# New orders of the steps on five engines in layer 0 and layer one, and attention's products with the value rows in two halves

**Profiler page.** How to read it: one execution, slowest core, us unless ns; L and a number is a source line. 1 busy time by engine, 2 the same in 40 slices (tenths; PEclk the granted TensorE clock), 3 DMA queues, 4 the chain that set the end, 5 groups by cost and what they waited for, 6 DMA issues and landing times.

```text
span 604.5 us, 18659 instructions
## 1 busy us (share of the span) xinstructions
PE 540.7 (89%) x5842; PEld 463.5 (77%) x5853; DVE 398.0 (66%) x1440; ACT 374.2 (62%) x799; POOL 296.7 (49%) x308
## 2 busy tenths in 40 slices
PE   7888888688999979898999998998989789999991
PEld 3555665466999958687888887887778779999991
DVE  6987888983433313366786876869776646668882
ACT  2367777885666523465655666466786577888870
POOL 1366777744000048440285736366476574555541
PEclk9989999889999989999999999999999899999996
DMA  8922999122333211020534202033322122236364
GB/s 281 377 53 96 399 401 389 54 75 81 108 102 103 81 35 45 23 53 3 181 82 162 71 20 59 17 80 77 77 65 60 51 81 72 72 90 195 88 192 135
DMA packets 75774, 70.81 MB, mean 117 GB/s; under 512 B 26802, under 2 KB 63012, under 8 KB 75300
## 3 DMA queue, kind: packets, MB, share of 16 engines
q1 hardware_dynamic: 67968, 55.34, 29.5%
q0 software_dynamic: 6400, 13.19, 6.7%
q10 hardware_dynamic: 1316, 1.15, 0.6%
HBM read 30.19 MB, written 39.46 MB: 115 GB/s over the span
## 4 chain that ended last, share of the span: by engine, by line
PE 44%; issue 6%; DVE 5%; POOL 5%; ACT 1%; DMA 1%; DVEq 1%; ACTq 0%; POOLq 0%
PE u_py L1721 7%; PE u_py L1883 6%; PE u_pz L1864 6%; PE u_pg L1864 3%; PE u_pf L1883 3%; PE u_pg L1764 2%; PE u_pz L1710 2%; PE u_pz L1712 2%; PE u_pz L1711 2%; PE u_pg L1772 2%; POOL rows_dram L1571 1%; PE u_pg L1786 1%; POOL u_eo_ew L1534 1%; PE u_pe L1736 1%; PE u_pf L1742 1%
## 5 line engine op out<-in xcount | busy, mean ns | idle before, releaser
L1581 POOL DMA_INDIRECT y_dram<-u_hh,v_to x71 | 68.1, 960 | 59.8 <-DVE u_hh L2657 47.9
L1571 POOL DMA_INDIRECT rows_dram<-u_row,u_slots x64 | 62.8, 982 | 46.8 <-DVE u_slots L2527 30.3
L1721 PE MATMUL u_py<-cwo,u_hh 128*128 128x128 f32 x512 | 68.4, 280 | 2.6 <-issue 1.7
L1721 PEld LDWEIGHTS u_py<-cwo,u_hh 128*128 128x128 f32 x512 | 63.5, 193 | 7.4 <-issue 4.4
L1883 PE MATMUL u_py<-w,v_h 128*128 x384 | 52.4, 279 | 7.3 <-DVE u_hh L2657 4.0
L2109 ACT ACTIVATE u_hh<-u_pz 128x512 f32<-128x512 f32 x64 | 37.9, 595 | 29.0 <-PE u_pz L1712 25.0
L1864 PE MATMUL u_pz<-v_xT,v_held 128*128 128x128 f32 x384 | 52.7, 283 | 3.2 <-DVE v_h L2637 2.6
L1883 PEld LDWEIGHTS u_py<-w,v_h 128*128 128x128 f32 x384 | 46.6, 191 | 10.0 <-issue 9.9
L2182 ACT ACTIVATE v_held<-w 128x512 f32 x71 | 44.9, 633 | 12.1 <-PE u_pz L1864 3.8
L1864 PEld LDWEIGHTS u_pz<-v_xT,v_held 128*128 128x128 f32 x384 | 48.1, 197 | 4.4 <-issue 3.1
L2189 ACT ACTIVATE v_h<-u_pz,p_bT 128x128 f32<-128x128 f32 x124 | 36.4, 366 | 11.9 <-PE u_pz L1864 10.6
(11 more groups left out here) (386 smaller groups left out, 1494.4 us busy)
## 6 DMA issues: line engine op xcount, KB each, us to landing
rows_dram<-zero SPq DMA_DIRECT2D x1, 17160.0 KB
v_x<-rows_dram SPq DMA_DIRECT2D x71, 65.0 KB
w<-in_mw SPq DMA_DIRECT2D x2, 2048.0 KB
cwt<-in_cw SPq DMA_DIRECT2D x1, 2560.0 KB
xs_dram<-zero SPq DMA_DIRECT2D x1, 2240.0 KB, 12.6
e_xs<-xs_dram SPq DMA_DIRECT2D x35, 64.0 KB, 1.9
eo_dram<-e_y SPq DMA_DIRECT2D x35, 64.0 KB, 1.5
x_dram<-x SPq DMA_DIRECT2D x8, 256.0 KB
```

Source lines behind the costliest of these rows:

```text
L1571: pool.indirect_dma_start(rows_dram, bass.IndirectOffsetOnAxis(ap=slots[:, q, k, u:u + 1], axis=0), row[:, q, k, u, :], None).then_inc(sen ...
L1581: pool.indirect_dma_start(y_dram, bass.IndirectOffsetOnAxis(ap=vto[t % XR][:], axis=0), vy[:, t % XR, :], None).then_inc(v_sent[t % XR], 16)
L1721: last = nc.tensor.matmul(py[:, u * D:(u + 1) * D], hh[:, e % HR, u * P:(u + 1) * P], cwo[:, m * KF + k], start=(k == 0 and u == 0), stop= ...
```

**Timings so far.**

| what | us |
|---|---|
| runs | 606.59, 607.19, 609.14 (median 607.19) |
| profiled execution | 606.2, its span 604.5 |
| layer 0 | 0 to 142.7 |
| typed experts | 142.7 to 215.2 |
| layer one, loop | 215.2 to 412.3 |
| layer one, tail | 412.3 to 500.8 |
| row tiles, combine, store | 500.8 to 604.5 |

**Task.**

```python
x = x + _L0_ffn_ref(_L0_cond_ref(x, itok_B_0_8, ...), w_gate, w_up, w_down)
x = x + _L1_ffn_ref(_L1_cond_ref(x, itok_B_0_2, ...), ...)

# _L0_cond: a two-layer adapter chosen by the sequence's language, x added, layernorm with the language's gain
# _L0_ffn:  _bitlinear(silu(_bitlinear(x, w_gate)) * _bitlinear(x, w_up), w_down), rows quantised to 8 bits
# _L1_cond: expert of the sequence's type and two shared experts, mixed by a softmax of the first position
# _L1_ffn:  layernorm, attention (16 heads of 8 over 32 positions), x added,
#           layernorm, mixture of 8 experts (two of them for each row), x added
```

**Patch.** Nothing that is computed changes. Layer 0 and layer one get new orders of the same steps on PE, ACT, DVE and POOL: in layer 0's prologue, loop and end, in layer one's loop and in its tail. The buffer `sd`, which `outer` reads, holds four pairs and not two, so that `outer(p)` may come later behind `scales(p)`. `dve_slots` moves ahead of `statistics(1)`. `attend(i)` is now `attend(i,0)` and `attend(i,1)`, each for two tiles, with a semaphore count of its own, so that DVE's `divided(i,0)` needs only the first. `typed_experts` and the rolled loop of row tiles stay.

The diff at its core:

The buffer:

```diff
-        sd = sb("l_sd", [P, 2, 2], stack=st)
+        sd = sb("l_sd", [P, 4, 2], stack=st)
```

PE in layer 0's loop:

```diff
                 for i in range(1, TAIL):
-                    up(2 * i, 0)
-                    second(i + 2)
-                    up(2 * i, 1)
-                    if block_ok(i + 3):
-                        first(i + 3, 0)
-                    turn_inner(2 * i - 1)
-                    turn_rows(i + 1)
                     up(2 * i + 1, 0)
                     if block_ok(i + 3):
                         first(i + 3, 1)
                     down(2 * i - 1)
                     up(2 * i + 1, 1)
-                    turn_inner(2 * i)
                     if block_ok(i + 3):
                         first(i + 3, 2)
                     if block_ok(i + 4):
                         turn_x(i + 4)
+                    turn_inner(2 * i)
+                    up(2 * i + 2, 0)
                     down(2 * i)
+                    second(i + 3)
+                    if block_ok(i + 4):
+                        first(i + 4, 0)
+                    up(2 * i + 2, 1)
+                    turn_inner(2 * i + 1)
+                    turn_rows(i + 2)
```

DVE in layer 0's loop:

```diff
                 for i in range(1, TAIL):
-                    inner(2 * i, 0)
-                    rows(i + 1)
-                    residual(i + 2)
+                    statistics(i + 2)
                     inner(2 * i, 1)
-                    statistics(i + 2)
                     scales(2 * i)
                     inner(2 * i + 1, 0)
-                    outer(2 * i - 1)
                     inner(2 * i + 1, 1)
                     scales(2 * i + 1)
+                    outer(2 * i - 1)
+                    rows(i + 2)
                     outer(2 * i)
+                    inner(2 * i + 2, 0)
+                    residual(i + 3)
```

DVE at the end of layer 0:

```diff
+                scales(15)
+                outer(13)
+                gate_hidden(1)
+                outer(14)
                 spread_constants()
-                outer(NP2 - 1)
+                outer(15)
```

POOL in layer 0:

```diff
                 for i in range(-1, LAST + 1):
+                    if pair_ok(2 * i - 2):
+                        scatter(2 * i - 2)
                     if block_ok(i + 2):
                         root(i + 2)
                         scale(i + 2)
-                    if pair_ok(2 * i - 2):
-                        scatter(2 * i - 2)
                     if pair_ok(2 * i - 1):
                         scatter(2 * i - 1)
```

POOL in layer one's loop:

```diff
                 for i in range(FIRST, NB):
+                    if ok(i - 3):
+                        root2(i - 3)
+                    if ok(i - 4):
+                        added(i - 4)
+                    if ok(i - 1):
+                        root1(i - 1)
                     if ok(i + 2):
                         gather(i + 2)
+                    if ok(i - 4):
+                        scatter(i - 4, 1)
+                    if ok(i - 3):
+                        scatter(i - 3, 0)
                     if ok(i - 1):
                         carried(i - 1)
```

POOL in the tail:

```diff
-                added(NB - 1)
                 send(NB - 1, 0, 0)
                 send(NB - 1, 0, 1)
+                scatter_row(8)
                 send(NB - 1, 0, 2)
                 send(NB - 1, 0, 3)
                 send(NB - 1, 1, 0)
+                added(NB - 1)
```

DVE in the tail:

```diff
                 result_row(12)
+                hidden_row(13)
                 deal(0)
-                hidden_row(13)
                 deal(1)
```

`attend` on PE, and the wait of `divided` on DVE:

```diff
-                def attend(i):
+                def attend(i, h):
...
-                    claim("g0")
-                    claim("g1")
-                    for u in range(SB):
+                    claim(f"g{h}")
+                    for u in (2 * h, 2 * h + 1):
...
-                    free["g0"] = (o_made, 2 * i + 1)
-                    free["g1"] = (o_made, 2 * i + 2)
+                    free[f"g{h}"] = (o_made, 2 * i + h + 1)
...
-                    dve.wait_ge(pv_made, i + 1)
+                    dve.wait_ge(pv_made, 2 * i + h + 1)
```

More of the change, by code:

```diff
@@ L638, in _ @@
                 turn_x(0)
-                for k in range(NK):
-                    first(0, k)
+                first(0, 0)
+                first(0, 1)
+                first(0, 2)
                 begin.pe_ranks(pe, totals_of_types, ranks_of_types)
@@ L938, in _ @@
                 residual(1)
+                begin.dve_slots(dve, ranks_of_types)
                 statistics(1)
                 inner(0, 0)
-                begin.dve_slots(dve, ranks_of_types)
                 inner(0, 1)
+                inner(1, 0)
                 scales(0)
-                inner(1, 0)
                 residual(2)
+                statistics(2)
+                rows(1)
                 inner(1, 1)
-                statistics(2)
                 scales(1)
-                rows(1)
@@ L961, in _ @@
                     scales(2 * i + 1)
+                    outer(2 * i - 1)
+                    rows(i + 2)
                     outer(2 * i)
-                for q in range(2 * TAIL, NP2):
-                    inner(q, 0)
-                    if q % 2 == 0 and q // 2 + 1 < NB:
-                        rows(q // 2 + 1)
-                    if q > 2 * TAIL:
-                        outer(q - 2)
-                    if q == 2 * TAIL:
-                        residual(NB - 1)
-                    inner(q, 1)
-                    if q == 2 * TAIL:
-                        statistics(NB - 1)
-                    scales(q)
-                    if q == NP2 - 3:
-                        gate_split()
-                    if q > NP2 - 3:
-                        gate_hidden(q - NP2 + 2)
@@ L979, in _ @@
-                outer(NP2 - 2)
+                    inner(2 * i + 2, 0)
+                    residual(i + 3)
+                statistics(7)
+                inner(10, 1)
+                scales(10)
+                inner(11, 0)
+                outer(9)
+                inner(11, 1)
+                scales(11)
+                inner(12, 0)
+                inner(12, 1)
+                rows(7)
+                outer(10)
+                scales(12)
+                inner(13, 0)
+                inner(13, 1)
@@ L980, in _ @@
+                outer(11)
+                scales(13)
+                inner(14, 0)
+                gate_split()
+                inner(14, 1)
+                outer(12)
+                scales(14)
+                inner(15, 0)
+                inner(15, 1)
+                gate_hidden(0)
+                scales(15)
+                outer(13)
+                gate_hidden(1)
+                outer(14)
                 spread_constants()
-                outer(NP2 - 1)
+                outer(15)
@@ L1696, in share, with idle @@
                         .then_inc(wtok_summed, 1)
+                def idle(i):
+                    if i == -1:
+                        nc.tensor.matmul(py[:], ident[:], cwo[:, 0:SB, :], start=True, stop=True)
                 def turn_x(i):
@@ L1902, in _ @@
                 for i in range(FIRST, NB):
+                    if ok(i):
+                        first(i, 0, 3)
                     if ok(i - 2):
@@ L1919, in _ @@
                     share(i)
+                    if ok(i - 3):
+                        logits(i - 3)
+                    if ok(i - 1):
+                        turn_normed(i - 1)
+                    if ok(i):
+                        second(i, 0, 3)
+                    if ok(i - 2):
+                        turn_p(i - 2, 2)
                     if ok(i):
@@ L1940, in _ @@
                     if ok(i - 2):
-                        attend(i - 2)
+                        attend(i - 2, 0)
+                        attend(i - 2, 1)
                     if ok(i):
@@ L1949, in _ @@
                         scores(i - 1, 0)
+                    if ok(i + 1):
+                        turn_x(i + 1)
                     if ok(i):
                         second(i, 1, 1)
-                    if ok(i + 1):
-                        turn_x(i + 1)
-                    if i == -1:
-                        nc.tensor.matmul(py[:], ident[:], cwo[:, 0:SB, :], start=True, stop=True)
+                    idle(i)
                     if ok(i - 2):
```

413 lines of the change are left out of this document (219 added, 194 removed).

**After the run.** The kernel now needs 0.65% less time.

The changed kernel takes 603.61 us in the median of 20 runs (598.99 to 607.39), the kernel before 607.20 in 20 runs beside them: the ratio is 0.9935, interval 0.9915 to 0.9955, so 3 to 5 us faster. The forecast was 597.4 and a range of 585 to 607: the side was right, the size was not, less than half of the 9.8 us came. The median lies inside the range, and beside the first rival's 602.8, by two errors of opposite sign (term B gave more than was taken, term F took time where it should have given some): that is luck.

The account below looks back on a forecast made before the run. No engine is full in layer 0's steady part, where four queues wait in a ring; PE bounds layer one's loop. Terms -2.0 - 2.4 + 0.2 - 1.9 - 0.7 - 3.0 = -9.8 us, from 607.19 to 597.4; range 585 to 607.

Parts of the forecast that it names:

- first rival: The waits only move: layer 0 keeps its 13.8 us a block and the tail gains nothing; 602.8 us, chance 0.17.
- B: Layer 0's four block periods, root(3) to root(7): one of two turn_inner waits goes, 13.17 us a block, -2.4 us.
- F: Layer one's written-out tail: three priced places give 4.3 us together, of which -3.0 was taken; bounds 0 and -6.
- The prediction's own sign: The prediction is wrong if, among other things, the tail's idle time on PE stays near 13.6 us.
- The three places: In the tail: added(7) moved, 1.2 us; hidden_row(13) ahead of deal(0), 1.6; slow clock in two first_row, about 1.5; together 4.3.
- second rival: Deeper gain: layer 0's blocks fall to POOL's 12.0 us, the tail gives 6, the 2.53 gap vanishes; 587.4 us, chance 0.13.
- A: Layer 0's first blocks, before root(3): rows(1) sooner and inner(2,1) behind statistics(3) on DVE, -2.0 us; bounds 0 and -2.7.
- third rival: Ports: in layer 0's steady blocks both scales on DVE lose 1.2 us each beside POOL's scaling; 605.3 us, chance 0.06.
- C: Layer 0's end: DVE's last three outer stand behind the last scales and reach POOL together, +0.2 us; bounds -1.25 and +1.5.
- D: Layer one's start: root1(0) ahead of four gathers on POOL, PE's 1.52 us wait goes, -1.9 us; bounds 0 and -2.7.
- E: Attend in halves, five blocks of layer one's loop: divided(i,0) can start at half the products, -0.7 us; bounds 0 and -1.1.
- fourth rival: Slower: in layer 0 POOL's root and scale stand behind a scatter waiting for late outer; 610.2 us or more, chance 0.09.

Follow-up runs that it names:

- no_tail: The changed kernel with the tail's old order: 600.93 us, ratio 0.9865 to the kernel before.
- again: The changed kernel unchanged, run a second time: 604.08 us, ratio 0.9913 to the kernel before.
- three_parts: Kernel before plus layer 0's new orders, POOL's new order in layer one's loop and attend in halves, tail all old: 598.41 us, ratio 0.9833.
- best: three_parts plus two moves in the old tail, added(7) behind five sends and hidden_row(13) ahead of deal(0): 596.01 us, ratio 0.9815 to the kernel before.
- best_whole_attend: best with attend in one piece: 597.83 us, ratio 0.9860 to the kernel before.
- added_later: The changed kernel with added(7) on POOL four steps later still, behind two more sends and two more scatters: 601.45 us, ratio 0.9913 to the kernel before.
- two_moves: Kernel before with only added(7) moved behind five sends on POOL and hidden_row(13) ahead of deal(0) on DVE: 604.56 us, ratio 0.9930.
- act_patch_old: The changed kernel with ACT's first stretch of the tail in its old order: 607.09 us, ratio 0.9961 to the kernel before.

**Why the prediction was wrong, point by point.**

**F, the tail, is the step that failed**: "Together 4.3. Not all of it can stay, ... so I take 3.0", where it measured a loss of 3 us in the trace and about as much in the ratios (no_tail against the whole). The prediction's own sign came: the tail's idle time is 15.2 us, where it was 13.6. The three places gave about what was taken for them, 0.9930 alone and 1.8 to 2.7 us in the traces, less than the 4.3 of their sum, since in neither trace were the clock's 1.5 and the wait of 1.60 both won. What failed was to price three places of an order with some eighty moved lines and to take the others at nothing. The tail's first part lost 2.3 to 2.5 us (two new waits for ACT, 1.71 and 1.58, for one of 1.40 for DVE). And of the wait of 1.45 the cause moved along: `added(7)` now stands beside `deal(4)`, and 1.89 took its place. The clause on the waits that go elsewhere was the right thought, but it was bounded at 0, and the bound should have been below it. The clock may have added to it: granted 0.96 in the tail in place of 0.98, but 0.94 and 0.89 in its second part in two executions of the same kernel.

**B was under-sized**: -4.6 where -2.4 was taken, inside its bounds. A block takes 12.6 to 12.7 us in all thirteen traces with layer 0's new orders, 13.7 to 13.9 in the six without, so this is the change's doing. The prediction left one of the two waits of `turn_inner` standing. The waits of PE and the others in the same four blocks (us in total, times, longest; the first row's longest, 2.3, is the one ahead of `root(3)`):

```profile
POOL l_rs L1074 <- DVE l_ve L867: 4.2, 5, 2.3
...
DVE l_amx L882 <- POOL l_nrm L1090: 2.0, 4, 0.5
...
PE l_pu L563 <- DVE l_m L902: 1.8, 5, 0.8
...
PEld l_pm L575 <- ACT l_mq L758: 0.3, 1, 0.3
```

Both are gone but for 0.3 us of PE's weight loading, and `second` doesn't wait either. What bounds a block now is neither the first rival's `second` nor POOL alone but POOL and DVE one behind the other: `root(4)` starts at 65.08, `scale` ends at 72.07 (the row at 70.81), DVE's `rows` wait 0.5 for it, and from there DVE's `rows`, `outer`, `inner`, `residual` and `statistics` lead to `root(5)` at 77.73, which waits 0.49. That is 12.65 us, close to POOL's 12.04 of the second rival. Which of the moves inside layer 0 brings it wasn't tried one by one; that it is the rows made a block sooner is read from these waits and not shown.

**A was over-sized**: -0.7 for -2.0, and smaller than the spread of single executions: `root(3)` starts between 51.4 and 53.2 us in the thirteen traces with the new prologue (51.41 in again, about the 51.3 that was forecast), between 52.4 and 54.1 in the six with the old one, 0.8 apart on the mean. What A left out is DVE beside POOL, which the third rival looked for in the steady blocks. In the prologue DVE's two-column operation of `scales` is held up twice until POOL's multiplication ends (DVE, POOL):

```profile
36.55 1.28 DVE L910 TENSOR_SCALAR l_sc<-l_am 128x2 f32<-128x2 f32 x1
...
45.03 1.16 DVE L910 TENSOR_SCALAR l_sc<-l_am 128x2 f32<-128x2 f32 x1
```

```profile
36.53 1.27 POOL L1086 TENSOR_TENSOR l_ng<-l_nm,gb 128x512 f32<-128x512 f32 x1
...
44.90 1.27 POOL L1086 TENSOR_TENSOR l_ng<-l_nm,gb 128x512 f32<-128x512 f32 x1
```

1.28 and 1.16 in place of 0.17, together 2.1 us. That this is what A lacks isn't shown: in four traces (three_parts among them) the second one takes only 0.32 or 0.33, and `root(3)` starts there no sooner, at 52.3 to 53.2, because DVE then waits for ACT and POOL instead (three_parts, DVE):

```profile
45.32 0.32 DVE L910 TENSOR_SCALAR l_sc<-l_am 128x2 f32<-128x2 f32 x1
...
47.16 0.75 DVE L902 SCALAR_TENSOR_TENSOR l_m<-l_pu,l_su,l_g 128x512 f32<-128x512 f32 x1 [0.74 <-ACT l_g L751]
48.71 0.69 DVE L882 TENSOR_REDUCE l_amx<-l_nrm 128x4 f32<-128x512 f32 x1 [0.81 <-POOL l_nrm L1090]
```

In the steady blocks it stays short, and the third rival fell. By the Trainium skill, "SBUF — State Buffer", section "Who interferes with whom", the one that comes second waits until the other is done; the trace agrees here: 36.55 + 1.28 ends within 0.03 us of 36.53 + 1.27. Two rows above don't fit it: `u_over` (476.26) and `weigh_row` (479.29) began 0.64 and 0.41 us before POOL's operation, and ended with it all the same.

The prediction read the operation at 72.06 as one that lost 0.43 us, a third of the price, and counted that against the third rival. POOL's multiplication beside it, of the kernel before, had begun earlier:

```profile
71.36 1.27 POOL L1036 TENSOR_TENSOR l_ng<-l_nm,gb 128x512 f32<-128x512 f32 x1
```

It ended at 72.63, DVE's operation at 72.66: it lost all that was left. The rival fell because in the new blocks `scales` comes just as POOL's first multiplication ends (70.70, for 69.44 + 1.28), not because the loss would be small.

**C** was +0.2 and measured -0.7; the last scatters do follow one another without a wait, as described, but the first of them is there sooner than was worked out. **D** had the wait right: the 1.52 is gone in all fourteen traces with POOL's new order, -1.9 was forecast, -2.3 + 0.6 is what the first trace shows, and alone it measured 0.9965 (2.1 us). But a single execution doesn't always have that time. From the end of layer 0's last scatter to the first scores it took 111.42 us before, 109.78 in the first execution of the change and 111.36 in the second; of the fourteen traces six have 109.6 to 109.8 and eight 111.2 to 111.7. In these eight, and in none of the six, PE works at a granted 0.61 for 4.4 us behind a wait of 2.0 for DVE's `u_mid` (in again from 224.64 on):

```profile
224.64 1.19 PE L1776 MATMUL u_py<-cwo,u_hh 128*128 128x128 f32 x8 [1.98 <-DVE u_mid L2448]
```

In the first execution `root1(0)` waits for its variance alone:

```profile
234.73 1.04 POOL L1598 TENSOR_TENSOR u_rs<-u_ve,p_half 128x4 f32<-128x4 f32 x1 [4.39 <-DVE u_ve L2472]
```

**E** can't be settled: alone the halves measured 0.9943, and best against best_whole_attend 0.9815 to 0.9860 with overlapping intervals, more than the 0.7 that PE's idle time allows; no wait in the traces answers to it. Among the ten traces with the loop's old orders on PE, ACT and DVE the loop takes 158.1 us on the mean in the five with the halves (157.1 to 159.5) and 160.6 in the five without (158.7 to 162.1); 1.5 of these 2.5 us are gaps without a wait, which the prediction took out of its account. The loop's other orders, which the prediction took at nothing, cost some 2 us. The fourth rival (POOL's `root` behind a late `outer`) didn't come: POOL's wait for `x` in the steady blocks is 0.36 us.

Put together from the traces: -6.1 for layer 0 (forecast -4.2), -1.7 at layer one's start (-1.9), +1.6 in the loop without the gaps (-0.7), +3.0 in the tail (-3.0): -3.2, and the ratio of 0.9935 is -3.9. The profiled execution's own -7.3 is 4.2 more, the two gaps that it happened not to have. That the sum comes so near the ratio is in part chance, since A, D and the tail each differ by 1 to 3 us between two executions of the same kernel.

**What to carry to other kernels.**

Where an order of a hundred steps changes, three priced waits say little of the rest: price each stretch from both sides, loss too, or try each stretch alone, for here one stretch gave 6 to 7 us and another took 3 to 4 back. Look where a moved operation lands, not only what it leaves: POOL's addition held up DVE at its new place as at the old. And a profiled execution can be 5 us from its kernel's median, so a gain by stages needs more than one trace: layer 0 is shorter in thirteen traces out of thirteen, layer one's start in six out of fourteen.

**What the runs showed of the hardware.**

A DVE operation of 2, 48 or 128 columns ended within 0.1 us of POOL's operation on 128x512 elements that ran beside it: 1.28 and 1.16 us (`scales`, 0.17 elsewhere), 1.96 (`u_over`, 0.19 in added_later), 1.78 (`weigh_row` in two_moves). Gaps of PE behind which the profile shows no wait, 0.9 to 2.7 us long, come and go between executions of one kernel: none over 0.8 us from 215 us on in the first execution of the change, one of 1.90 in the second, two of 1.70 and 2.53 in the one of before. They are part of the spread of the runs. Their places are fixed: in the nineteen traces each gap over 0.8 us in layer one stands ahead of the last 3 matmuls of a `second`, the last 5 of a `value_rows` or the last 35, 29 or 20 of the 128 of an `attend`, but for the one of 1.60 in act_patch_old, which is a wait for `hold_row(0)`. What they are no run shows. PE's clock is another part. The tail's second part, of the same 507 matmuls in the same order, took 58.5 us at a granted 0.94 in the first execution of the change and 60.8 at 0.89 in the second (windows of the one and of the other):

```profile
435.20:493.70 58.50, 49.66 (x507) 46.02 (x507) 34.92 (x170) 38.43 (x107) 36.13 (x38) 0.94 0.22 59
```

```profile
438.00:498.80 60.80, 52.18 (x507) 48.63 (x508) 34.91 (x170) 38.48 (x107) 36.21 (x38) 0.89 0.21 57
```
